# Storing each split projection to scratch as eight transfers of sixteen partitions instead of two of 128

## The diff under test

Each store runs over eight groups of 16 partitions, one group for each head of the projection. One transfer takes both the high and the low part of its group, where before one transfer took all 128 partitions of one part. The bytes, their place in `scratch`, the order of the work and the waits stay; the semaphore of a store now rises by 8 x 16 instead of 2 x 16, and whoever waits for the store waits for all of it, as before.

```
                 j = split_no[(t, a, b, m)]
                 emptied(sp, (t, a, b, m))
-                for half_ in range(2):
-                    sp.dma_start(scratch[j, half_, :, :, :, 0:n].rearrange("two d a n -> a (two d) n"), st[:, j % 2, half_, 0:n]
+                for g in range(2 * (HP // 2)):
+                    pair, par = divmod(g, 2)
+                    sp.dma_start(scratch[j, :, par, :, pair, 0:n].rearrange("s d n -> d s n"), st[g * D:(g + 1) * D, j % 2, :, 0:n]
                                  ).then_inc(sem(f"stout{j % 2}"), mark(f"stout{j % 2}", j, by=16))
```

## The program it belongs to

```
q = (h @ w_q + b_q).reshape(B, L, H, D)            # H = 16 heads, D = 16
k, v = split(ctx @ w_kv + b_kv)
scores = einsum('bqhd,bkhd->bhqk', q, k) / sqrt(D)
o = einsum('bhqk,bkhd->bqhd', softmax(scores), v)
x = x + gate * (o @ w_o + b_o)
```

## Baseline

| what | us |
|---|---|
| median of three runs | 2005.98 (1996.12 to 2007.63) |
| the profiled execution's own time | 2001.89 |
| its span | 2000.1 |
| TensorE busy | 1347.0 (67%) |
| VectorE busy | 1245.0 (62%) |
| ScalarE busy | 680.8 (34%) |
| GpSimd busy | 404.8 (20%) |
| queue of most hardware transfers | 40904 packets, 58.58 MB, 12.5% of 16 engines |

### One profiled run, no edit

How to read it: one execution, slowest core, us unless ns; L and a number is a source line. 1 busy time by engine, 2 the same in 40 slices (tenths; PEclk the granted TensorE clock), 3 DMA queues, 4 the chain that set the end, 5 groups by cost and what they waited for, 6 DMA issues and landing times. The chain is left out here.

```text
span 2000.1 us, 25332 instructions
## 1 busy us (share of the span) xinstructions
PE 1347.0 (67%) x9073; PEld 701.9 (35%) x9073; DVE 1245.0 (62%) x3167; ACT 680.8 (34%) x820; POOL 404.8 (20%) x320
## 2 busy tenths in 40 slices
PE   2474737778767776747983637345355799799997
PEld 2132312124122111323652325132133465655665
DVE  6444467686867784655553646598999777534443
ACT  1231304554625665313441313124223122243331
POOL 5121203002010000301210611255665340000000
PEclk9676758898968998666996666666565899889998
DMA  4232240103110011131005260211100310000000
GB/s 162 62 69 72 46 80 30 35 24 65 27 22 7 27 25 27 39 64 43 6 3 106 85 107 12 54 19 43 32 3 14 126 45 1 11 1 11 12 1 21
DMA packets 49600, 82.05 MB, mean 41 GB/s; under 512 B 18326, under 2 KB 28827, under 8 KB 46491
## 3 DMA queue, kind: packets, MB, share of 16 engines
q1 hardware_dynamic: 40904, 58.58, 12.5%
q10 hardware_dynamic: 5020, 10.32, 3.1%
q0 software_dynamic: 3552, 11.54, 2.0%
HBM read 52.38 MB, written 17.26 MB: 35 GB/s over the span
## 5 line engine op out<-in xcount | busy, mean ns | idle before, releaser
L1115 ACT ACTIVATE area<-psum 128x1024 f32<-128x1024 f32 (+1 forms) x352 | 350.8, 1023 | 499.1 <-PE psum L784 414.2
L1400 DVE TENSOR_REDUCE mhalves<-psum 128x2 f16<-128x1024 f32 x256 | 307.7, 1224 | 65.2 <-PE psum L730 60.3
L813 PE MATMUL psum<-area,vreg 128*32 128x512 f32 (+1 forms) x1408 | 224.5, 716 | 18.9 <-DVE area L1469 15.7
L784 PE MATMUL psum<-qs,kreg 49*128 49x512 f16 (+1 forms) x640 | 138.9, 438 | 85.6 <-DVE mhalves L1400 28.9
L1736 POOL TENSOR_SCALAR cols<-mv 128x8 f32<-128x8 f32 x16 | 3.9, 245 | 935.2 <-DVE mv L1350 935.2
L730 PE MATMUL psum<-kreg,qs 49*128 49x512 f16 x512 | 110.2, 430 | 71.9 <-ACT area L1115 38.2
L589 PE MATMUL psum<-wa,ht 128*128 128x256 f32 (+1 forms) x512 | 123.2, 407 | 50.4 <-DMA ht<-onorm 34.6
L738 PE MATMUL psum<-kreg,qs 49*128 49x77 f16 (+1 forms) x1024 | 55.1, 252 | 146.1 <-DMA qs<-zrow 113.7
L589 PE MATMUL psum<-ht,wm 128*128 128x512 f16 x576 | 128.8, 385 | 14.2 <-ACT area L1141 8.2
L784 PEld LDWEIGHTS psum<-qs,kreg 49*128 49x128 f16 (+1 forms) x640 | 32.5, 101 | 281.9 <-issue 124.5
L589 PEld LDWEIGHTS psum<-wa,ht 128*128 128x128 f32 (+1 forms) x512 | 96.8, 194 | 77.3 <-issue 58.1
(11 more groups left out here) (206 smaller groups left out, 2314.0 us busy)
## 6 DMA issues: line engine op xcount, KB each, us to landing
scratch<-kreg SPq DMA_DIRECT2D x56, 256.0 KB
qs<-scratch SPq DMA_DIRECT2D x78, 128.0 KB
ht<-onorm SPq DMA_DIRECT2D x288, 32.0 KB, 2.0
qs<-scratch ACTq DMA_DIRECT2D x42, 128.0 KB
kreg<-scratch SPq DMA_DIRECT2D x30, 128.0 KB, 5.7
stage<-in_L_xcond_w_m_dram POOLq DMA_DIRECT2D x12, 256.0 KB, 3.7
stage<-in_L_xcond_e_w_dram POOLq DMA_DIRECT2D x12, 256.0 KB, 3.1
wm<-in_L_xcond_w_ada_dram SPq DMA_DIRECT2D x1, 2304.0 KB, 19.3
```

The lines of the kernel that those rows point to most:

```text
L784: mm = pe.matmul(sl[k][0:nk, j * 512:(j + 1) * 512], ks[lo:lo + HALF, p, at_:at_ + nk], qs[lo:lo + HALF, p, qh * 512:(qh + 1) * 512], star ...
L813: mm = pe.matmul(o[32 * c:32 * c + 32, :], vsf[0:nk, tile_at[vt] + j * DV:tile_at[vt] + j * DV + 32], e[qh][0:nk, j, :], start=(kt == 0), ...
L1115: act.activation(pr[0:nk, n % RP, :], src[0:nk, :], ACT.Exp, scale=SCALE).then_inc(free(("s", a, b, i)), 1)
L1400: dve.tensor_reduce(mhalves[:, p % 2, n, :, t:t + 1], src, AX.X, ALU.max, negate=True).then_inc(free(("p1", a, b, p, u)), 1)
```

## Timing with the edit

The kernel now needs 0.82% more time.

The changed kernel took 2020.97 us as the median of seven runs (2011.27 to 2027.69), the kernel before 2003.9 us in seven runs beside it (1996.12 to 2008.44). The ratio is 1.0082, with a 95% interval of 1.0052 to 1.0111: slower, by about 17 us.

A forecast was written before the change was run, and what follows sets the result against it. The prediction took the kernel, where the change acts, to be bound by latency through one issuing queue; 7 + 6 + 25 = 38 us more gave 2042 us, with a range of 2012 to 2080.

The forecast's parts named there:

- the direction: Whole kernel: it gets slower, by over 1% with chance 0.72.
- The price of an issue: SyncE's queue, each store: eight issues cost about 4.1 us instead of 1.1, 3 us more for each of 34 stores.
- what earlier landing gives back: Stores that are awaited: smaller transfers land somewhat sooner after their issue, giving back perhaps 1 us a store.
- the windowed attention's start: First projections of the windowed attention: same form as before the first attention, so 6 us longer.
- eighteen stores beside other calls: Stores one step apart hold up packing, refills and loads; half of 3 us shows for sixteen to eighteen, about 25 us.
- its rival: Everywhere: added issues fall into SyncE's idle time and finer transfers shorten the loads' waits; near 2000 us; within 1%: chance 0.23.
- The start of the first attention: Four stores before the first attention: issue alone takes 16 us where they took 9.4, so about 7 us longer.
- The stores four steps apart beside the full self attention: Eight stores beside the full self attention: spread four steps apart, their added issues hide and add nothing.

The follow-up runs named there:

- second profile of the change: The changed kernel run and profiled once more, with nothing altered, timed beside the kernel before: 2021.28 us, ratio 1.0116.

## Looking back

### Why the direction was right and the size wrong

**The main cause.** The measured slowdown is what is left of two larger effects. SyncE issues its transfers one after the other, and the eight issues of a store take 3.60 us where two took 1.20 us; the loads, the packing and the refill of the staging buffer wait behind them. That issues alone slow this kernel was shown with six nearly empty transfers added to each store of the kernel before, its data in the same two transfers: it took 2045 us instead of 2001. In the changed kernel most of that cost comes back, by the estimate below, because the finer transfers land sooner. Of the 17 to 20 us that remain, about 13 are lost at a single place, the seam into the full self attention, where the loads of the next scores go out in a worse order: with the order restored the changed kernel took 2008 us, beside 2002 us for the kernel before (ratio 1.0038, 1.0012 to 1.0064). The direction holds without that seam, but barely. Four transfers a store took 1993 us, eight 2021 and sixteen 2094.5.

**The price of an issue was somewhat high.** The prediction took 4.1 us for eight issues, from 0.42 us in the loads and 0.62 in the packing. Where nothing held them up they took 3.60 us (0.45 each) against 1.20, so a store costs the queue 2.4 us more, not 3, and the 34 stores 82 us, not 100.

**The failed step: what earlier landing gives back.** The prediction allowed perhaps 1 us per store, where a store is awaited, and otherwise priced the change by its issues: 6 us more for the windowed attention's start and 25 us for eighteen stores beside other calls. In place of that the stores' earlier landing outweighed the issues at the windowed start and nearly cancelled them beside the other calls (2 to 7 us net, worked out below). At the windowed start the four stores took 15.0 us instead of 17.6, and the kernel got 2 to 4 us faster up to the first packing, in both profiles of the change. Before the change a store keeps few DMA engines busy: while only stores were under way 26 to 27% of the 16 engines were busy, at 97 to 100 GB/s, and after it 78 to 81%, at 135 to 140. With the slow landing, ScalarE stood 7.64 and 4.03 us for its buffers in that stretch; with the fast one, 4.01 and 2.65. The Trainium skill, "DMA: Bandwidth & Descriptors", section "Why a DMA increments its semaphore by 16 and not by 1", says that the number of engines is the largest one up to 16 that divides the slowest dimension of both access patterns. The trace agrees: the old store's slowest dimension on the DRAM side is the four head pairs, and its busy share is a quarter; the new one's is sixteen channels, and its busy share is about four fifths. The shape of the transfer was in the diff, and the prediction did not ask what it does to the landing; that the finer transfers might land early enough stood only in its rival.

**How much each part is worth.** This is an estimate, since no run has the new spread with two issues. From four to eight transfers a store's issue grew from 1.75 to 3.60 us and the time by 28 us, 15 us per microsecond of issue; with the empty transfers it grew by 3.95 us and the time by 44 us, 11 per microsecond. (From eight to sixteen it was 20, so the price is not constant.) At 11 to 15 the change's 2.4 us cost 27 to 36 us. As the net, timed on the same chip, was 20 us and about 13 us of it was lost at the seam, some 20 to 29 us came back through the earlier landing. The predicted 38 us were about the gross cost; that the measured 17 to 20 us lie no further below it is owed to the seam, which the prediction did not have.

**The other terms.** The start of the first attention was forecast at 7 us and came to 4.4 us. The stores beside the other calls were forecast at 25 us. In the second profile of the change (19.1 us longer in all) what is left for them is about 16: 19.1 less 4.5 for the first start, less 2.2 behind the last store, plus 3.8 gained at the windowed start. But 13.8 of these 16 us arose at the seam into the full self attention, so the stores themselves cost about 2 us net; in the first profile it is 7. The stores four steps apart beside the full self attention hid, as forecast: over the whole of its first batch the shift changed by less than 1 us.

**Where part of the gain went.** The prediction did not have this. At the seam into the full self attention ScalarE's loads, which are needed later, wait for the last store to land. Now they went out 1.6 us behind that store's last issue instead of 10.6, and so 1.0 us ahead of SyncE's loads instead of 5.8 us behind them. The first scores, which need SyncE's, then started 21 us after their last load instead of 12. Holding ScalarE's loads back brought the scores to 8 us behind SyncE's last load and took 13 us off the changed kernel, from 2021 to 2008 us (on two chips, with the kernel before at 2001 and 2002 us; in ratios to it, from 1.0082 or 1.0116 to 1.0038). In the kernel before the same hold brought nothing that can be measured (ratio 0.998, 0.995 to 1.001). The Trainium skill says, on the same page in "Issuing engines are not separate DMA queues", that transfers of all issuing engines run on the same 16 DMA engines and interleave; the trace agrees, with the engines' busy share at 1.03 to 1.06 from 260 to 275 us while both sets were under way.

**What stays open.** How much the new spread would bring with only two issues was not run, nor four transfers together with the hold. The step from four transfers to eight changes the size of a transfer along with the number of issues: at the windowed start 64% of the engines moved 177 GB/s with four (1049 to 1054 us of that run), and 78 to 81% moved 135 to 140 with eight, so a finer transfer keeps the engines busy longer for the same bytes. What that costs where loads run beside the stores was not separated from the issues. Nor is it known why the second profile of the change is 7 us shorter than the first, a difference that builds up between the first attention and the windowed one.

### What to carry to other kernels

Before splitting or merging a transfer, read two things off it: the issues that it adds to its queue, times the price of one there, and over how many DMA engines its outermost dimension spreads it, which shows as the busy share of a stretch that holds nothing else, as long as the queue always has the next transfer out (with sixteen transfers a store it had not, and the share was 28 to 32% in spite of the spread). Here four transfers of 32 partitions had much of the spread at half of the issues, and of the three splits that were run they were the only one that was not slower. When a transfer lands earlier, look at what it releases: loads that nobody needs yet may take the engines from those that the next stage waits for.

### What the runs showed of the hardware that was not expected

An issue that carries 8 KB (16 partitions x 2 x 256 bytes) took 0.67 us on SyncE's queue, more than one that carries 64 KB (0.45 us): the bytes do not set the price of an issue. And stores of 256 KB in one transfer, whose slowest dimension on the DRAM side is four, kept only a quarter of the DMA engines busy (26 to 27%), with nothing else under way.
